# The down product of a mixture of experts: fp32 on 28 pieces of 128 rows in place of split fp32r on 32 halves of 112

## The edit

The down product on whole pieces of 128 rows, in fp32.

The 16 x 224 = 3584 inner rows of all experts are taken as 28 pieces of 128 rows. Four experts fill seven pieces, and `chunks(e)` gives the pieces that are complete once expert e is there: 1, 2, 2 and 2. The activations lie side by side in a ring of eight experts, so that a transpose can run across two of them. Activations and down weights stay fp32, and one fp32 matmul for each piece takes the place of three fp32r ones for each half. GpSimd's splitting, VectorE's `actT_lo` and their semaphores go.

```diff
+    AR = 8
+    QUAD = 4
+    EC = E * I // P
-    dww = at("dww", [IH, E, 2, DM], 64)
+    dww = at("dww", [P, EC, DM], 64)
-    acts = at("acts", [T, AD, I], 8)
+    acts = at("acts", [T, AR * I], 117)
-    actT_hi = at("actT_hi", [IH, 2, 2, T], 45, F32R)
-    actT_lo = at("actT_lo", [IH, 2, 2, T], 32, F32R)
+    actT = at("actT", [P, 2, 2, T], 45)
-    dw_hi = at("dw_hi", [IH, DS, 2, DM], 117, F32R)
-    dw_lo = at("dw_lo", [IH, DS, 2, DM], 123, F32R)
+    def chunks(e):
+
+        q = e // QUAD * QUAD
+        return range(q * I // P + (e - q) * I // P, q * I // P + (e - q + 1) * I // P)
...
-            down_v = down_proj.rearrange("e (a p) d -> p e a d", p=IH)
-            for a in range(2):
-                sp.dma_start(dww[:, :, a, :], down_v[:, :, a, :]).then_inc(ld_dw, 16)
+            down_v = down_proj.rearrange("e i d -> (e i) d").rearrange("(c p) d -> p c d", p=P)
+            for c0, c1 in ((0, EC // 2), (EC // 2, EC)):
+                sp.dma_start(dww[:, c0:c1, :], down_v[:, c0:c1, :]).then_inc(ld_dw, 16)
...
-            pool.wait_ge(t_done, G * KT + 1)
-            pool.wait_ge(ld_dw, 32)
-            for e in range(E):
-                if e >= DS:
-                    pool.wait_ge(dn_done, e - DS + 1)
-                src, hi, lo = (w[:, i, :, :].rearrange("p a d -> p (a d)") for w, i in (
-                    (dww, e), (dw_hi, e % DS), (dw_lo, e % DS)))
-                pool.tensor_scalar(out=hi, in0=src, scalar1=1.0, scalar2=0.0, op0=ALU.mult,
-                                   op1=ALU.add).then_inc(dh_ready, 1)
-                pool.wait_ge(dh_ready, e + 1)
-                pool.tensor_tensor(out=lo, in0=src, in1=hi.bitcast(F32), op=ALU.subtract).then_inc(dl_ready, 1)
-                if e == 1:
-                    rstd_of(pool, 3)
+            rstd_of(pool, 3)
...
             def turn_acts(e):
                 pe.wait_ge(act_ready, e + 1)
                 if e >= 2:
-                    pe.wait_ge(al_ready, e - 1)
-                for a in range(2):
-                    last = nc.tensor.transpose(a_bank[e % 2][0:IH, T * a:T * a + T], acts[:, e % AD, IH * a:IH * a + IH],
-                                               ident[:, :])
+                    pe.wait_ge(actT_ready, e - 1)
+                for n, c in enumerate(chunks(e)):
+                    c0 = P * c % (AR * I)
+                    last = nc.tensor.transpose(a_bank[e % 2][:, T * n:T * n + T], acts[:, c0:c0 + P], ident[:, :])
                 last.then_inc(at_done, 1)
 
             def down(e):
-                pe.wait_ge(al_ready, e + 1)
-                pe.wait_ge(dl_ready, e + 1)
-                for a in range(2):
-                    last = halves_product(d_bank[:, 0:DM], (actT_hi[:, e % 2, a, :], actT_lo[:, e % 2, a, :]),
-                                          (dw_hi[:, e % DS, a, :], dw_lo[:, e % DS, a, :]),
-                                          e == 0 and a == 0, e == E - 1 and a == 1)
+                pe.wait_ge(actT_ready, e + 1)
+                if e == 0:
+                    pe.wait_ge(ld_dw, 32)
+                for n, c in enumerate(chunks(e)):
+                    last = nc.tensor.matmul(d_bank[:, 0:DM], actT[:, e % 2, n, :], dww[:, c, :],
+                                            start=(c == 0), stop=(c == EC - 1))
                 last.then_inc(dn_done, 1)
...
-                    nc.scalar.activation(flat(actT_hi[:, i % 2, :, :]), a_bank[i % 2][0:IH, 0:2 * T],
-                                         ACT.Copy).then_inc(ah_ready, 1)
+                    n = len(chunks(i))
+                    nc.scalar.activation(flat(actT[:, i % 2, 0:n, :]), a_bank[i % 2][:, 0:n * T],
+                                         ACT.Copy).then_inc(actT_ready, 1)
...
-            for e in range(E + TL):
-                if e >= TL:
-                    i = e - TL
-                    dve.wait_ge(ah_ready, i + 1)
-                    nc.vector.tensor_tensor(out=flat(actT_lo[:, i % 2, :, :]), in0=a_bank[i % 2][0:IH, 0:2 * T],
-                                            in1=flat(actT_hi[:, i % 2, :, :]).bitcast(F32),
-                                            op=ALU.subtract).then_inc(al_ready, 1)
-                if e < E:
-                    dve.wait_ge(silu_done, e + 1)
-                    if e >= AD:
-                        dve.wait_ge(at_done, e - AD + 1)
-                    nc.vector.scalar_tensor_tensor(out=acts[:, e % AD, :], in0=silu_g[:, e % 2, :],
-                                                   scalar=top[:, e:e + 1], in1=gu_bank[e % GU][:, I:2 * I],
-                                                   op0=ALU.mult, op1=ALU.mult).then_inc(act_ready, 1)
+            for e in range(E):
+                dve.wait_ge(silu_done, e + 1)
+                if e > AR - 2:
+                    dve.wait_ge(at_done, e - AR + 2)
+                nc.vector.scalar_tensor_tensor(out=acts[:, e % AR * I:(e % AR + 1) * I], in0=silu_g[:, e % 2, :],
+                                               scalar=top[:, e:e + 1], in1=gu_bank[e % GU][:, I:2 * I],
+                                               op0=ALU.mult, op1=ALU.mult).then_inc(act_ready, 1)
```

More of the change, by code:

```diff
@@ L46, in perceiver_layer @@
     E, I = gate_proj.shape[0], gate_proj.shape[2]
-    IH = I // 2
     DA = DM // P
@@ L51, in perceiver_layer @@
     PT = 3
-    WS, DS = 5, 3
+    WS = 5
     EW = 2
@@ L55, in perceiver_layer @@
     TL = 2
-    AD = 3
+    AR = 8
+    QUAD = 4
+    EC = E * I // P
     GU = 4
@@ L270, in perceiver_layer @@
     vo_done, voT_ready, y_done, y_added = map(sem, ("vo_done", "voT_ready", "y_done", "y_added"))
-    xT_out_a, xT_out_v, s1_ready, xh_ready, xl_ready, gh_ready, gl_ready, ah_ready, al_ready, dh_ready, dl_ready = map(sem, (
-        "xT_out_a", "xT_out_v", "s1_ready", "xh_ready", "xl_ready", "gh_ready", "gl_ready", "ah_ready", "al_ready",
-        "dh_ready", "dl_ready"))
+    xT_out_a, xT_out_v, s1_ready, xh_ready, xl_ready, gh_ready, gl_ready, actT_ready = map(sem, (
+        "xT_out_a", "xT_out_v", "s1_ready", "xh_ready", "xl_ready", "gh_ready", "gl_ready", "actT_ready"))
     xT_turned, pr_done, clip_done, sig_done, oo_ready, ooT_done, ooT_ready, mo_done = map(sem, (
```

## The program it belongs to

```python
def _L0_ffn_ref(x, router_w, expert_bias, gate_proj, up_proj, down_proj):
    TOP_K = 4
    logits = jnp.einsum('bsh,eh->bse', x, router_w) + expert_bias
    scores = jax.nn.softmax(logits, axis=-1)
    top_w, top_idx = jax.lax.top_k(scores, TOP_K)
    top_w = top_w / jnp.sum(top_w, axis=-1, keepdims=True)
    g = jnp.einsum('bsh,khe->bske', x, gate_proj)      # gate_proj: 16 x 256 x 224
    u = jnp.einsum('bsh,khe->bske', x, up_proj)        # up_proj:   16 x 256 x 224
    act = jax.nn.silu(g) * u
    out = jnp.einsum('bske,keh->bskh', act, down_proj) # down_proj: 16 x 224 x 256
    sel = jnp.take_along_axis(out, top_idx[..., None], axis=2)
    return jnp.sum(sel * top_w[..., None], axis=2)
```

## Baseline

| what | value |
|---|---|
| time, median of 3 runs | 265.67 us (265.67 to 265.78) |
| the profiled execution: its time, its span | 265.74 us, 264.0 us |
| mean granted TensorE clock | 0.992 |
| TensorE matmuls busy | 249.3 us (94% of the span) |
| VectorE busy | 188.7 us (71%) |
| ScalarE busy | 163.1 us (62%) |
| GpSimd busy | 78.5 us (30%) |
| GpSimd dw_lo, L471, 16 of 1599 ns | 25.6 us |
| GpSimd dw_hi, L468, 16 of 1017 ns | 16.3 us |

### One profiled run, no edit

How to read it: one execution, slowest core, us unless ns; L and a number is a source line. 1 busy time by engine, 2 the same in 40 slices (tenths; PEclk the granted TensorE clock), 3 DMA queues, 4 the chain that set the end, 5 groups by cost and what they waited for, 6 DMA issues and landing times.

```text
span 264.0 us, 4265 instructions
## 1 busy us (share of the span) xinstructions
PE 249.3 (94%) x1315; PEld 203.0 (77%) x1315; DVE 188.7 (71%) x501; ACT 163.1 (62%) x497; POOL 78.5 (30%) x141
## 2 busy tenths in 40 slices
PE   6999999999999999999999999999998799997783
PEld 5766868788888888888888888888885549977673
DVE  0875776888887777768859786676587966996731
ACT  3676987578877666675626766475577348764230
POOL 3720372340133000260000000000002631999993
PEclk9999999999999999999999999999999999999996
DMA  6999201644761341344441440399998000000000
GB/s 204 393 376 352 54 0 58 268 160 164 253 220 27 140 164 22 139 160 161 118 178 67 161 159 4 116 379 328 261 278 309 4 0 0 1 4 0 0 2 20
DMA packets 21351, 37.66 MB, mean 143 GB/s; under 512 B 2369, under 2 KB 17745, under 8 KB 18897
## 3 DMA queue, kind: packets, MB, share of 16 engines
q1 hardware_dynamic: 21184, 37.13, 42.0%
q10 hardware_dynamic: 144, 0.26, 0.3%
HBM read 37.12 MB, written 0.26 MB: 142 GB/s over the span
## 4 chain that ended last, share of the span: by engine, by line
PE 73%; POOL 17%; DVE 4%; issue 3%; DMA 1%; ACT 1%; POOLq 1%; DVEq 0%; ACTq 0%
PE bank L613 11%; PE bank L508 11%; PE bank L510 10%; PE bank L509 10%; POOL dw_lo L471 7%; PE bank L633 6%; PE bank L631 6%; PE bank L632 6%; POOL dw_hi L468 5%; PE bank L550 3%; PE bank L672 2%; PE bank L490 2%; DMA ctx_sb<-in_ctx 1%; PE bank L660 1%; PE bank L761 1%
## 5 line engine op out<-in xcount | busy, mean ns | idle before, releaser
L911 ACT ACTIVATE pT_hi<-bank 128x512 fp32r<-128x512 f32 x63 | 37.2, 596 | 38.6 <-PE bank L613 38.6
L1165 DVE TENSOR_TENSOR pT_lo<-bank,pT_hi 128x512 fp32r<-128x512 f32 x63 | 43.4, 690 | 24.0 <-ACT pT_hi L911 23.2
L1121 DVE CUSTOM_DVE_ANT_0 prob<-bank,rbc 128x512 f32<-128x512 f32 x64 | 43.1, 684 | 1.6
L930 ACT ACTIVATE bank<-bank 128x128 f32<-128x128 f32 x128 | 34.1, 268 | 13.6 <-PE bank L510 13.2
L613 PE MATMUL bank<-ident,prob 128*128 128x128 f32 x256 | 38.4, 272 | 0.0
L613 PEld LDWEIGHTS bank<-ident,prob 128*128 128x128 f32 x256 | 31.5, 140 | 8.2 <-DVE pT_lo L1165 0.5
L1104 DVE BATCH_NORM_STATS2 bn<-bank 128x6 f32<-128x128 f32 x128 | 28.5, 284 | 12.1 <-PE bank L510 12.0
L631 PE MATMUL bank<-pT_hi,ctx_hi 128*128 128x512 f32 (+1 forms) x65 | 30.5, 470 | 0.0
L863 ACT ACTIVATE prob<-prob,nmax 128x2048 f32<-128x2048 f32 x15 | 30.0, 1999 | 0.0
L322 POOL TENSOR_TENSOR rstd<-mv,mhalf 128x1 f32<-128x1 f32 x4 | 2.2, 556 | 91.6 <-DVE mv L1027 91.6
L508 PE MATMUL bank<-wk_hi,ctxT_hi 128*128 128x512 f32 x64 | 28.1, 439 | 0.0
(11 more groups left out here) (178 smaller groups left out, 490.3 us busy)
## 6 DMA issues: line engine op xcount, KB each, us to landing
rbc<-rk_rows SPq DMA_DIRECT2D x16, 1024.0 KB, 4.7
dww<-in_L_ffn_down_proj SPq DMA_DIRECT2D x2, 1792.0 KB, 17.1
guw<-in_L_ffn_gate_proj SPq DMA_DIRECT2D x4, 672.0 KB, 6.6
guw<-in_L_ffn_up_proj SPq DMA_DIRECT2D x4, 672.0 KB, 8.0
wq_sb<-in_L_xattn_Wq SPq DMA_DIRECT2D x1, 2048.0 KB, 10.6
wo<-in_L_xattn_Wo SPq DMA_DIRECT2D x1, 2048.0 KB, 18.0
ctx_sb<-in_ctx SPq DMA_DIRECT2D x4, 256.0 KB, 4.5
wv<-in_L_xattn_Wv SPq DMA_DIRECT2D x1, 1024.0 KB, 12.5
```

Of the source, the lines that this page charges most:

```text
L911: nc.scalar.activation(pT_hi[:, m % PT, :], t_bank[m % 2][:, :], ACT.Copy).then_inc(hi_done, 1)
L930: last = nc.scalar.activation(kj, kj, ACT.Square, accum_out=ssq[:, g, j, t:t + 1])
L1121: nc.vector.tensor_tensor_reduce(out=prob[g % 2][:, j, c0], in0=s_bank[n % 3][:, :], in1=rbc[h % 2][:, c0], scale=1.0, scalar=-3.0e38, op0 ...
L1165: nc.vector.tensor_tensor(out=pT_lo[:, m % PT, :], in0=t_bank[m % 2][:, :], in1=pT_hi[:, m % PT, :].bitcast(F32), op=ALU.subtract).then_in ...
```

## Forecast, written ahead of the run

The prediction took GpSimd's splitting of the down weights, not TensorE, to bound the kernel from the first expert's down product on. 265.67 less 7.4 in the expert stage and 1.0 ahead of it gave 257.2 us, range 255.2 to 260.0.

## Timing with the edit

Run time went down by 3.4%.

The changed kernel takes 256.76 us (256.55 to 256.91) against 265.73 us: a ratio of 0.9659, 95% interval 0.9642 to 0.9676, or 9.0 us less. The forecast was 257.2 us. The span went from 264.0 to 254.8 us. GpSimd's busy time went from 78.5 to 37.1 us, VectorE's from 188.7 to 178.6 us, TensorE's only from 249.3 to 247.0 us.

The account below looks back on a forecast made before the run.

Parts of the forecast that it names:

- The main cause: Expert stage, from the first expert's down product on: GpSimd's splitting of the down weights, not TensorE, bounds the old kernel.
- The pace after the change: Expert stage: TensorE sets the pace at about 2.2 us an expert, with an fp32 product at about 0.45 us.
- The stage's gain: Expert stage from 224.6 us on: it ends at 253.9 us against 261.3 us before, 7.4 us less.
- The gain ahead of the stage: Before the expert stage: splits of experts 0 to 2 no longer run beside VectorE's short path, estimated at 1 us.
- The sum: Whole kernel: 265.67 - 7.4 - 1.0 = 257.2 us.
- The way to the other side: Expert stage: fp32 products between fp32r ones cost some 0.75 us, 8.4 us over 28, giving 266.3 us; chance of slower 0.03.
- The step that failed: Old expert stage: 2.58 us an expert because each split waits for a product to free one of three buffers.

## Review

### Why the prediction was right, and where a step of it wasn't

**The main cause.** TensorE waited in the expert stage for GpSimd's split of the down weights, and the change does away with that split. TensorE's waits in the old kernel from 224 us on (us in all, times, longest):

```profile
PE bank L761 <- POOL dw_lo L471: 5.8, 8, 1.4
```

With the splits of experts 3 to 15 alone left out of the old kernel, TensorE's products and turns untouched, it took 257.84 us in place of 265.89 us, and from expert 4 on the stage took 29.4 us in place of 36.9 us, against 29.5 us in the changed kernel. Put back in full beside the new kernel, but with nobody waiting, the splits left that stretch at 29.5 us and the whole at 257.59 us. So in the stage the wait was the cost, neither the work of TensorE nor the load on the other engines. The new form of the product isn't faster by itself: in fp32 without the packing an expert took 2.32 us where the old form without its waits took 2.15 us, and the packing gave that back.

**The pace after the change** was put at about 2.2 us an expert, from 0.45 us for an fp32 product. It is 2.17 us on average, and a product 0.43 us. That 1.75 plain fp32 products cost about what six fp32r passes cost was right: four experts took 8.69 us in the changed kernel, and four times 2.15 us in the old one without the splits.

**The stage's gain** was put at 7.4 us, from expert 4 on. From the start of that expert's first product to the end of the last down product it went from 36.9 to 29.5 us: 7.4 us. What the sum left out is 0.6 us in the first experts, mostly because expert 0 fills only one piece of 128 rows.

Some 0.7 of the 7.4 us went through TensorE's clock, which the forecast didn't name: it took the end of the old stage from the trace as it stood. TensorE had waited 0.39, 0.77 and 0.99 us for the last three splits. Its granted clock was 1.00 from 258.4 to 259.6 us and 0.50, the lower level of 1.2 GHz, from 260 to 261 us, and the last down product took 1.64 us (259.69 to 261.33 us). With five buffers in the old kernel the same product took 0.96 us, at a granted clock of 1.00.

**The gain ahead of the stage** was put at 1 us, an estimate from one slow VectorE row. It is 1.05 us, the stretch from xn, a normalised input of the mixing layer, to the first gate and up product. With the first three splits put back beside the new kernel, that stretch was 14.52 us again in place of 13.46 us, with xn at 0.71 us for 0.41 us and gg, a product in the mixing layer, at 1.08 us for 0.41 us. With all sixteen put back it was 14.52 us too.

**The sum** came to 257.2 us, and 256.76 us was measured: 0.4 us less, with 0.6 us in the first experts that the sum left out. Its two terms came out at their forecast sizes.

**The way to the other side**, an fp32 product of 0.75 us between fp32r products, didn't come about. Two products take 0.86 us in the chain of waits, between the fp32r products of two experts.

**The step that failed** is the reason given for the old pace: that each split waits for a product to free one of three buffers. The old trace already spoke against it, since GpSimd has one idle stretch of 6.0 us, ahead of 224.64 us, and after it splits back to back. With five buffers in place of three the old kernel still took 263.89 us, in place of 265.95 us. The buffers fixed only how early GpSimd could start. The pace was GpSimd's own. Its size was misread too: the row at 258.24 us, where the forecast lets the chain leave the splitting, is the second half of the last split itself, which ends at 259.55 us. So thirteen splits took 34.9 us, or 2.69 us each in place of 2.58 us, and that is a mean of two paces. The groups of GpSimd's lines in the kernel before, first from 224.6 to 249.7 us, then from 249.8 to 260 us:

```profile
L471 POOL TENSOR_TENSOR dw_lo<-dww,dw_hi 112x512 fp32r<-112x512 f32 x8 | 14.2, 1777 | 0.7
L468 POOL TENSOR_SCALAR dw_hi<-dww 112x512 fp32r<-112x512 f32 x8 | 10.5, 1311 | 6.0 <-PE bank L763 6.0
```
```profile
L471 POOL TENSOR_TENSOR dw_lo<-dww,dw_hi 112x512 fp32r<-112x512 f32 x5 | 6.4, 1280 | 0.4
L468 POOL TENSOR_SCALAR dw_hi<-dww 112x512 fp32r<-112x512 f32 x5 | 3.1, 618 | 0.0
```

While VectorE still makes gu_lo, the low parts of the gate and up weights, a split takes 3.1 us (1777 + 1311 ns); once gu_lo is done it takes 1.9 us. The forecast used the mean only to say that GpSimd, not TensorE, was the slow one, so the error didn't reach the sum. It would have misled anybody who had mended the old kernel with more buffers.

**The meeting of the two engines.** In the timeline of the kernel before:

```profile
241.95 1.29 POOL L471 TENSOR_TENSOR dw_lo<-dww,dw_hi 112x512 fp32r<-112x512 f32 x1
242.13 2.05 DVE L1153 TENSOR_TENSOR gu_lo<-guw,gu_hi 128x896 fp32r<-128x896 f32 x1
...
243.20 1.46 POOL L468 TENSOR_SCALAR dw_hi<-dww 112x512 fp32r<-112x512 f32 x1
```

A dw_lo began at 241.95 us and took 1.29 us; VectorE's gu_lo began at 242.13 us and took 2.05 us, 1.0 us more than alone, about the rest of that dw_lo; and the dw_hi behind it took 1.46 us in place of 0.62 us, about the rest of that gu_lo. Here who comes second waits for about the rest of the first. Where the two start almost together the records don't tell who came first: four times dw_lo began 0.04 or 0.05 us ahead of gu_lo, as at 225.78 us, and it was dw_lo that took 2.25 to 2.29 us while gu_lo kept 1.08 or 1.09 us. The Trainium skill, in "SBUF — State Buffer", section "Who interferes with whom", says that a VectorE instruction with two inputs in SBUF contends with a GpSimd instruction that reads SBUF, and that issue order decides which of the two is blocked. The trace agrees, but for these four, whose order it doesn't show: gu_lo and gg, with two inputs in SBUF, went from 1.08 to 2.05 us and from 0.41 to 1.07 us, and zc, a VectorE instruction of the mixing layer that reads PSUM, took 0.41 us at 206.75 us with a split under way. The same section counts tensor_scalar among the operations that may take both ports; xn, one, took 0.70 us beside a split and 0.41 us without.

**What stays open.** That GpSimd would have kept up with TensorE's 2.15 us if gu_lo had not stood beside it (1.9 us a split) is read from rows at the stage's end; no run took gu_lo away.

### What to carry to other kernels

Before a product is rebuilt to save passes, look for what it waits for: here the new form was worth 9 us though TensorE did nearly the same work, most of it because it no longer needed an operand that the slowest engine prepared. When an engine sets the pace, read whether it has idle time ahead of each of its instructions: if it hasn't, more buffers give it only a head start, here 2 us. Whole pieces of 128 rows saved 2.4 us here, for 28 products and turns in place of 32, with TensorE setting the end; while another engine set it, such a saving would have gone into TensorE's waits (argued, not run).

### What the runs showed of the hardware that wasn't expected

- Splitting ahead of need can cost: with five buffers two splits moved to where VectorE ranks the experts, one cmp_b, a step of the ranking, went from 0.42 to 1.40 us, and TensorE was held for 1.22 us.
- After three waits of under 1 us each for the last splits, TensorE's granted clock was at 0.50 for the old kernel's last down product, which took 1.64 us in place of 0.96 us.
- GpSimd pays for the meeting as VectorE does: in the kernel before the same dw_hi took 0.62 us alone and up to 1.50 us beside gu_lo, the same dw_lo 1.28 and up to 2.29 us.
- An fp32 product of 256 columns took 0.43 us whether its weights had 112 rows or 128.
